# Node update of a two-layer graph network: each transfer over 125 partitions issued as one over 112 and one over 13

## The chip, the cores and the metric

The program runs on 1 core of one Trainium2 chip. Its engines are named as the profile names them: PE (TensorE, with its weight loads as PEld), DVE (VectorE), ACT (ScalarE), POOL (GpSimd) and SP (SyncE), each with a sequencer that works through its own list of instructions. Transfers here are issued by SP, ACT and POOL and are carried out by 16 DMA engines of the core. The metric is device time in microseconds (us), the median of the runs.

## The reference

A graph has N = 12500 nodes with 128 features each and 412500 directed edges (`src`, `dst`, sorted by `dst`). Two layers are computed, each followed by a residual and a layer norm:

```python
def _L0_gnn_ref(x, f_ij, rcut_ij, pairlist, ...):
    h = x @ w_in + b_in                                # [N, 64]
    Wij = (ssp(f_ij @ w_f1 + b_f1) @ w_f2 + b_f2) * rcut_ij[:, None]
    agg = jax.ops.segment_sum(h[idx_j] * Wij, idx_i, num_segments=n_atoms)
    return ssp(agg @ w_o1 + b_o1) @ w_o2 + b_o2        # [N, 128]

def _L1_gnn_ref(x, edge_index, W, b, gamma, beta):
    xw = x @ W
    dinv = rsqrt(deg)                                  # deg: edges into a node, plus its own loop
    out = segment_sum(xw[src] * (dinv[src] * dinv[dst])[:, None], dst) + b
    return relu(batch_norm(out, gamma, beta))

x = _layernorm(x + _L0_gnn_ref(...), axis=-1)
x = _layernorm(x + _L1_gnn_ref(...), axis=-1)
```

`ssp(v)` is softplus(v) - log 2.

## The kernel before

`program` runs five blocks one after the other: `setup` (x @ w_in, digits of the indices, degrees), `filter_layer` (edges of layer 0), `node_update`, `graph_layer` (edges of layer 1) and `norm_and_store`. The change touches `node_update` (L1847) alone. It stands between the sum over the edges of layer 0 and the gathering of layer 1.

Its work is cut by nodes. NP = 125 partitions hold NC = 100 nodes each (node = 100 p + c), and a batch g takes B = 4 of the 100 columns, so 500 nodes; there are NB = 25 batches. For each batch these steps are made:

- `load` (SP, L1893): 4 columns of the summed messages `agg_sum` to `agg[s]`, 125 partitions x 256 numbers of 4 bytes.
- `turn_agg` (PE, L1981), `copy_agg` (ACT, L2039), `hidden` (PE, L1996), `abs_relu` and `exp_ln` (ACT, L2050 to L2057), the sum `hid` (DVE, L2134) and `output` (PE, L1965): the two dense layers.
- residual and layer norm: DVE L2122, L1801, L1808, L1811, then the root on ACT (`norm_root`, L1817 and L1819), then `norm_rows` (DVE, L1826), which writes `xn[s]`.
- `store_x` (SP, L1898): `xn[s]` to the table `x1_tab`, 125 x 512 numbers. The profile writes this table as x_tab. `norm_rows` of batch g + 2 writes the same buffer and so waits for this store (`x1_stored[s]`).
- `turn_x` (PE, L1973), `copy_x` (ACT, L2045), `times_w` (PE, L1989), `scale_y` (ACT, L2064, four instructions, writes `yb[s]`), `high_part` (ACT, L2071): y = x1 @ W times dinv, and its first bfloat16 part. `high_part` also issues the store of `yb[s]` to `y_tab` from ACT (L2072), 125 x 512 numbers. `scale_y` two batches on waits for it.
- `split_y` (POOL, L1942 and L1945) with `mid_part` (ACT, L2077) makes the two other bfloat16 parts, and `store_parts` (SP, L1903) writes the three parts to `y_parts`, 125 x 1536 numbers of 2 bytes.
- `turn_y` (PE, L2002) and a copy (DVE, L2138) keep y turned in SBUF.

The order is written out by hand. `staged_wide` (L137) calls each engine's `stage` for k = -3 to 26, and hands it the batches k - 2 to k + 3, so that batches overlap; buffers with `[s]` are double. The 18 stages in the middle stand in a hardware loop of two stages a pass. In a stage SP issues, in this order, `load` of batch k + 3 (after PE has turned the old one), `store_parts` of batch k - 2 (after POOL's L1945) and `store_x` of batch k - 1. A wait at the head of SP's list holds up all behind it.

Before the stages SP loads the two degree rows (L1889, L1890); DVE L2110, ACT L2023 and DVE L2113 make dinv of them, and SP stores it (L1908). After the stages SP waits for its last stores, ACT for those of `y_tab`; then all engines meet at the end of the block, and `graph_layer` begins (first transfer L2221).

Three places outside `node_update` already issue a pair of 112 and 13 partitions (`WIDE` = 112): L384, L445 and L446 in `setup`, and one place in `filter_layer`.

Of the kernel before, what the change touches and what calls it, by code (L numbers as in the profile page):

```python
# [36 lines left out]
N, E = 12500, 412500  # L37
D, F, R = 128, 64, 32
# [11 lines left out]
B = 4  # L50
# [35 lines left out]
REST = BT - sum(SEG)  # L86
SEG_FROM = (201, 299)
WIDE = 112
X_USED = 5858
MROW = 3 * F + 2  # L90
HA, HB = 13, 8
# [1755 lines left out]
def node_update(nc, m, io):  # L1847
# [21 lines left out]
    with ExitStack() as ctx:  # L1869
# [16 lines left out]

        @block.sync
        def _(sp):
            sp.dma_start(m.dinv[:, :], m.deg_tab[0, 0:N].rearrange("(p c) -> p c", p=NP)).then_inc(deg_in, 16)  # L1889
            sp.dma_start(deg2, m.deg_tab[1, 0:N].rearrange("(p c) -> p c", p=NP)).then_inc(deg_in, 16)  # L1890

            def load(q, s):
                sp.dma_start(agg[s], m.agg_sum[0:N, :].rearrange("(p c) d -> p (c d)", p=NP)[:, bass.ds(q * (B * F), B * F)]  # L1893
                             ).then_inc(tabs_in[s], 16)

            def store_x(q, s):
                sp.wait_ge(norm.normed, ready(q, 2))
                sp.dma_start(m.x1_tab.rearrange("(p c) d -> p (c d)", p=NP)[:, bass.ds(q * (B * D), B * D)],  # L1898
                             xn[s]).then_inc(x1_stored[s], 16)

            def store_parts(q, s):
                sp.wait_ge(y_low, ready(q, 1))
                sp.dma_start(m.y_parts[0:N, :].rearrange("(p c) d -> p (c d)", p=NP)[:, bass.ds(q * (B * 3 * D), B * 3 * D)],  # L1903
                             yp[s].rearrange("p t n d -> p (t n d)")).then_inc(parts_stored[s], 16)
            load(0, 0)
            load(1, 1)
            sp.wait_ge(dinv_steps, 2)
            sp.dma_start(m.dinv_tab.rearrange("(p c) -> p c", p=NP), m.dinv[:, :]).then_inc(dinv_stored, 16)  # L1908

            def stage(at):  # L1910
                if at[3] and not (isinstance(at[3][0], int) and at[3][0] < 2):
                    g, s, _ = at[3]
                    sp.wait_ge(agg_turned, free(g))
                    load(g, s)
                if at[-2]:
                    store_parts(*at[-2][:2])
                if at[-1]:
                    store_x(*at[-1][:2])
            staged_wide(sp, NB, stage)
            sp.wait_ge(parts_stored[0], 16 * (NB // 2 + 2))  # L1920
            sp.wait_ge(parts_stored[1], 16 * (NB // 2 + 1))
            sp.wait_ge(x1_stored[0], 16 * (NB // 2 + 2))
            sp.wait_ge(x1_stored[1], 16 * (NB // 2 + 1))
            sp.wait_ge(dinv_stored, 16)

        @block.gpsimd
        def _(pool):
# [26 lines left out]
        @block.tensor  # L1954
        def _(pe):
            pe.sem_inc(agg_turned, 2)
            pe.sem_inc(out_made, 2)
            pe.sem_inc(x_turned, 2)
            pe.sem_inc(y_turned, 2)

            def output(g, s):
                pe.wait_ge(hid_done, ready(g, 1))
                pe.wait_ge(res_done, free(g))
                for t in range(B):
                    mm = pe.matmul(ps_o[:, D * t:D * t + D], hid[s][:, NP * t:NP * t + NP], m.wo2_s[:, :],  # L1965
                                   start=True, stop=True)
                mm.then_inc(out_made, 1)

            def turn_x(g, s):
                pe.wait_ge(norm.normed, ready(g, 2))  # L1970
                pe.wait_ge(xT_copied, free(g))
                for t in range(B):
                    tr = pe.transpose(ps_xT[:, NP * t:NP * t + NP], xn[s][:, D * t:D * t + D],  # L1973
                                      m.ident[0:NP, 0:NP])
                tr.then_inc(x_turned, 1)

            def turn_agg(g, s, turn):
                pe.wait_ge(tabs_in[s], 16 * turn + 16)
                pe.wait_ge(agg_copied, free(g))
                for t in range(B):  # L1980
                    tr = pe.matmul(ps_a[:, NP * t:NP * t + NP], agg[s][:, F * t:F * t + F], m.ident[0:NP, 0:NP],  # L1981
                                   start=True, stop=True)
                tr.then_inc(agg_turned, 1)

            def times_w(g):
                pe.wait_ge(xT_copied, ready(g, 1))
                pe.wait_ge(y_scaled, free(g))
                for t in range(B):
                    mm = pe.matmul(ps_y[:, D * t:D * t + D], xT[:, NP * t:NP * t + NP], m.W_s[:, :],  # L1989
                                   start=True, stop=True)  # L1990
                mm.then_inc(y_made, 1)

            def hidden(g):
                pe.wait_ge(agg_copied, ready(g, 1))
                pe.wait_ge(ln_made, free(g))
                pe.matmul(ps_h, m.wo1_s[:, :], aggT, start=True, stop=True).then_inc(hid_made, 1)  # L1996

            def turn_y(g, s):
                pe.wait_ge(y_scaled, ready(g, 1))
                pe.wait_ge(yT_copied, free(g))  # L2000
                for t in range(B):
                    tr = pe.transpose(ps_yT[:, NP * t:NP * t + NP], yb[s][:, D * t:D * t + D], m.ident[0:NP, 0:NP])  # L2002
                tr.then_inc(y_turned, 1)

            def stage(at):
                if at[1]:
                    turn_agg(*at[1])
                if at[-2]:
                    turn_y(*at[-2][:2])
                if at[-1]:  # L2010
                    turn_x(*at[-1][:2])
                if at[0]:
                    output(*at[0][:2])
                if at[1]:
                    hidden(at[1][0])
                if at[-1]:
                    times_w(at[-1][0])
            staged_wide(pe, NB, stage)

        @block.scalar  # L2020
        def _(act):
# [4 lines left out]
            act.sem_inc(ln_made, 1)  # L2026
            act.sem_inc(xT_copied, 1)
            act.sem_inc(y_scaled, 1)
            act.sem_inc(y_stored[0], 16)
            act.sem_inc(y_stored[1], 16)  # L2030
            act.sem_inc(parts_stored[0], 16)
            act.sem_inc(parts_stored[1], 16)
            act.wait_ge(dinv_steps, 2)

            def copy_agg(g):
# [22 lines left out]

            def scale_y(g, s, turn):
                act.wait_ge(y_made, ready(g, 0))  # L2060
                act.wait_ge(y_stored[s], 16 * turn + 16)
                act.wait_ge(y_turned, free(g))
                for t in range(B):
                    last = nc.scalar.activation(yb[s][:, D * t:D * t + D], ps_y[:, D * t:D * t + D], ACT.Copy,  # L2064
                                                scale=m.dinv[:, bass.ds(g * B + t, 1)])
                last.then_inc(y_scaled, 1)

            def high_part(g, s, turn):
                act.wait_ge(y_scaled, ready(g, 1))
                act.wait_ge(parts_stored[s], 16 * turn + 16)  # L2070
                nc.scalar.copy(yp[s][:, :, 0, :], yb[s].rearrange("p (t d) -> p t d", t=B)).then_inc(y_high, 1)  # L2071
                act.dma_start(m.y_tab[0:N, :].rearrange("(p c) d -> p (c d)", p=NP)[:, bass.ds(g * (B * D), B * D)],  # L2072
                              yb[s]).then_inc(y_stored[s], 16)

            def mid_part(g, s):
                act.wait_ge(y_left, ready(g, 0))
# [17 lines left out]
                if at[-1]:  # L2094
                    high_part(*at[-1])
            staged_wide(act, NB, stage)
            act.wait_ge(y_stored[0], 16 * (NB // 2 + 2))
            act.wait_ge(y_stored[1], 16 * (NB // 2 + 1))

        @block.vector  # L2100
        def _(dve):
            dve.sem_inc(x1_stored[0], 16)
            dve.sem_inc(x1_stored[1], 16)
            dve.sem_inc(norm.normed, 2)
            dve.sem_inc(hid_done, 1)
            dve.sem_inc(res_done, 1)
            dve.sem_inc(yT_copied, 1)
            dve.wait_ge(deg_in, 32)

            nc.vector.scalar_tensor_tensor(m.dinv[:, :], m.dinv[:, :], 1.0, deg2, ALU.add, ALU.add).then_inc(dinv_steps, 1)  # L2110
            nc.vector.memset(m.arena[:, N:NT], 0.0)
# [3 lines left out]
            def stage(at):  # L2115
                if at[0]:
                    g, s, turn = at[0]
                    dve.wait_ge(x_biased, ready(g, 0))
                    dve.sem_inc(norm.waited, 1)
                    dve.wait_ge(out_made, ready(g, 2))  # L2120
                    rows_here = m.xs_flat[:, bass.ds(g * (B * D), B * D)]
                    nc.vector.tensor_tensor(rows_here, rows_here, ps_o, ALU.add).then_inc(res_done, 1)  # L2122
                    dve.wait_ge(res_done, ready(g, 1))
                    norm_measure(nc, dve, m, norm, g, s)
                    dve.wait_ge(x1_stored[s], 16 * turn + 16)
                    dve.sem_inc(norm.waited, 1)
                    dve.wait_ge(x_turned, free(g))
                    dve.sem_inc(norm.waited, 1)
                    norm_rows(nc, dve, m, norm, g, s, xn[s])
# [677 lines left out]
```

## Time and profile before

| | us |
|---|---|
| median of 3 runs | 7513.93 |
| the 3 runs | 7498.69, 7516.11, 7513.93 |
| the profiled execution, its own time | 7511.49 |
| its span | 7509.8 |
| `node_update` in it, from its first transfer to the first of the next block | 4954.2 to 5206.0 |

| engine | busy us | share of the span |
|---|---|---|
| PE | 5888.8 | 78% |
| PEld | 4261.6 | 57% |
| DVE | 5381.3 | 72% |
| ACT | 3602.2 | 48% |
| POOL | 5249.8 | 70% |

These shares are means over the five blocks. The node update is 252 of the 7510 us, so what the change is worth must be read from this stretch alone. In timeline rows the columns are start, duration (both us), engine, line and operation, and in brackets the idle time before the row and what ended it. SPq, ACTq and POOLq are the engines' sequencers, which issue the transfers.

### The profile page before, as it was taken

The page shows a single profiled execution, that of the slowest core. Times are in us where ns is not written, and L with a number is a line of the kernel's source. Part 1 is how long each engine was busy: PE and PEld are TensorE (multiplying, and loading weights), DVE is VectorE, ACT ScalarE, POOL GpSimd, SP SyncE. Part 2 cuts the span into 40 slices and gives each one's busy share as a digit, 9 for nine tenths or more (in the row PEclk, how much of TensorE's full clock was granted, in tenths as well). Part 3 has the DMA queues.
Part 4 walks back from the last instruction along what each step waited for, and adds up shares of the span by engine and source line. Part 5 has one row for each costly group of instructions (what it writes and reads, how often), then busy time and mean ns, then how long its engine had stood idle before and what let it go on. Part 6 is the DMA issues. An engine that isn't in the chain of part 4 may idle for free. (4 is left out here: it accounts for less than half of the span.)

```text
span 7509.8 us, 155131 instructions
## 1 busy us (share of the span) xinstructions
PE 5888.8 (78%) x41800; PEld 4261.6 (57%) x41800; DVE 5381.3 (72%) x14198; ACT 3602.2 (48%) x5657; POOL 5249.8 (70%) x5375
## 2 busy tenths in 40 slices
PE   7777777777777888878777774666999999999994
PEld 6555555555555666666555553554666666666662
DVE  7766767677677888888888884445777777777774
ACT  2555555555555555555555552044333333333334
POOL 4677777777777777777777775534777777777770
PEclk5666666666666667676667776677999999999995
DMA  4222222111113333333333335744222222222222
GB/s 127 79 83 82 84 84 69 55 56 54 55 55 89 111 114 115 110 118 94 93 96 93 93 89 157 248 133 152 77 76 76 77 77 77 76 76 76 76 77 74
DMA packets 512098, 695.12 MB, mean 93 GB/s; under 512 B 255299, under 2 KB 367645, under 8 KB 510879
## 3 DMA queue, kind: packets, MB, share of 16 engines
q1 hardware_dynamic: 317008, 347.69, 16.3%
q0 software_dynamic: 181376, 321.40, 14.5%
q10 hardware_dynamic: 13498, 24.07, 1.0%
q14 instruction: 192, 1.56, 0.1%
q8 instruction: 24, 0.39, 0.0%
HBM read 450.80 MB, written 241.85 MB: 92 GB/s over the span
## 5 line engine op out<-in xcount | busy, mean ns | idle before, releaser
L1688 POOL DMA_INDIRECT msg_tab<-big x3224 | 3318.4, 1029 | 1076.3 <-issue 1076.0
L2239 POOL DMA_INDIRECT big<-y_parts,big x1616 | 1589.2, 983 | 547.7 <-issue 485.5
L2320 ACT CAST big<-ps 128x980 bf16<-128x980 f32 x804 | 783.9, 975 | 1272.3 <-PE ps L2268 1269.6
L2280 PE MATMUL ps<-big 128*128 128x384 bf16 x6566 | 1196.4, 326 | 0.2 <-ACT big L2320 0.2
L2372 DVE TENSOR_SCALAR big<-big,dstF 128x343 bf16<-128x343 f16 (+2 forms) x3216 | 981.9, 338 | 238.5 <-PE ps L2268 235.5
L1187 PEld LDWEIGHTS ps<-big 128*128 128x128 f32 x3224 | 651.4, 300 | 432.9 <-ACT big L1376 432.9
L1187 PE MATMUL ps<-big 128*128 128x128 f32 x3224 | 764.0, 412 | 154.6 <-ACT big L1376 154.6
L1381 ACT CAST big<-big 128x512 bf16<-128x512 f32 x403 | 249.2, 618 | 1213.4 <-DMA msg_tab<-big 1213.0
L1491 DVE TENSOR_TENSOR big<-big 128x512 f32<-128x512 f32 x403 | 279.2, 693 | 762.6 <-ACT big L1381 759.9
L2280 PEld LDWEIGHTS ps<-big 128*128 128x128 bf16 x6566 | 580.5, 97 | 347.9 <-issue 1.0
L1487 DVE TENSOR_REDUCE big<-big 128x8 f32<-128x784 f32 x403 | 637.7, 1582 | 13.7
L1206 PE MATMUL ps<-big 128*128 128x128 f32 x3224 | 632.8, 357 | 0.0
L1206 PEld LDWEIGHTS ps<-big 128*128 128x128 f32 x3224 | 540.9, 254 | 137.6 <-issue 137.6
L1229 PE MATMUL ps<-big 128*128 128x192 bf16 x2037 | 309.8, 324 | 386.4 <-DVE big L1531 386.4
L1197 PEld LDWEIGHTS ps<-big 128*128 128x128 bf16 x9672 | 570.2, 130 | 5.1
L1179 PE MATMUL ps<-big 2*128 2x512 bf16 x806 | 339.0, 512 | 283.0 <-ACT big L1365 283.0
L1197 PE MATMUL ps<-big 128*128 128x64 bf16 x9672 | 554.3, 234 | 0.0
L1229 PEld LDWEIGHTS ps<-big 128*128 128x128 bf16 x2037 | 253.4, 154 | 420.8 <-issue 240.8
L2371 DVE TENSOR_SCALAR big<-big,srcF 128x128 bf16<-128x128 f16 x1608 | 418.8, 260 | 78.3 <-PE ps L2268 72.2
L1369 ACT ACTIVATE big<-big 128x1024 bf16<-128x1024 bf16 x403 | 425.8, 1057 | 63.6 <-ACT big L1365 40.2
L1365 ACT ACTIVATE big<-ps,big 128x1024 bf16<-128x1024 f32 x403 | 441.1, 1095 | 0.0
L2254 PE MATMUL ps<-big 128*128 128x128 bf16 x4848 | 308.6, 221 | 150.8 <-DMA big<-y_parts,big 140.7
(289 smaller groups left out, 10740.7 us busy)
## 6 DMA issues: line engine op xcount, KB each, us to landing
arena<-msg_tab SPq DMA_DIRECT2D x97, 727.5 KB, 4.6
big<-msg_tab SPq DMA_DIRECT2D x97, 630.5 KB, 4.1
big<-in_edge_attr SPq DMA_DIRECT2D x403, 128.0 KB
msg_tab<-big POOLq DMA_INDIRECT x3224
big<-msg_tab SPq DMA_DIRECT2D x97, 388.0 KB, 3.4
msg_tab<-big SPq DMA_DIRECT2D x97, 291.0 KB
big<-y_parts,big POOLq DMA_INDIRECT x1616
big<-h_parts SPq DMA_DIRECT2D x403, 48.0 KB
```

Source lines behind the costliest of these rows:

```text
L1187: mm = pe.matmul(ps_hid[:, P * q:P * q + P], m.w1_s[:, q % 2, :], attrT[:, P * (q // 2):P * (q // 2) + P], start=True, stop=True)
L1197: mm = pe.matmul(ps_row[:, F * j:F * j + F], pick[s][:, P * j:P * j + P], hwin[s][:, F * n:F * n + F], start=(n == 0), stop=(n == 2))
L1206: mm = pe.matmul(ps_filt[:, P * q:P * q + P], hid[s][:, P * q:P * q + P], m.w2_s[:, :], start=False, stop=(q == J // 2 - 1), skip_group_ch ...
L1229: mm = pe.matmul(ps_seg, hots[:, :, r], seg[s][:, r, 0:3 * F], start=(r == 0), stop=(r == n - 1))
L1365: nc.scalar.activation(far, ps_dst, ACT.Abs, bias=m.negwin[:, bass.ds(g, 1)]).then_inc(far_done, 1)
L1369: nc.scalar.activation(pick[s], far, ACT.Relu, bias=1.0, scale=-1.0, accum_out=count[s]).then_inc(pick_done, 1)
L1487: nc.vector.tensor_reduce(rank[s], prod.rearrange("p h j -> p j h"), AX.X, ALU.add).then_inc(rank_done, 1)
L1688: nc.gpsimd.indirect_dma_start(out=m.msg_tab[:, :], out_offset=bass.IndirectOffsetOnAxis(ap=sidx[s][:, j:j + 1], axis=0), in_=row[s][:, j, ...
L2239: nc.gpsimd.indirect_dma_start(out=m.grow[s][:, 3 * D * j:3 * D * j + 3 * D], out_offset=None, in_=m.y_parts[:, :], in_offset=bass.Indirec ...
L2280: mm = pe.matmul(ps_rows, m.cnt[h][:, a, :], m.y_part[:, HALF * h + a, :], start=(h == 0 and a == 0), stop=(h == 1 and a == HALF - 1))
L2320: nc.scalar.copy(m.cnt[h][:, :, SLOTS * i:SLOTS * i + SLOTS].rearrange("p h (a w) -> p h a w", a=2), ps_cnt[i % 2][:, :, 0:SIDE * HALF].re ...
L2372: last = nc.vector.tensor_scalar(hot_cols(i, t), m.iota_half[:, 0:width_m[t]], 512.0 * h, m.dstF[:, bass.ds(at, 1)], ALU.add, ALU.is_equal)
```

## The change

All transfers of `node_update` that go over 125 partitions are issued as two, partitions 0 to 111 and 112 to 124. Both add 16 to the same semaphore, so every count that these semaphores are compared with is doubled. Nothing else is changed; the final loads and stores of `norm_and_store`, which also go over 125 partitions, stay as they are.

```diff
+PIECES = ((0, WIDE), (WIDE, NP))
...
-            sp.dma_start(m.dinv[:, :], m.deg_tab[0, 0:N].rearrange("(p c) -> p c", p=NP)).then_inc(deg_in, 16)
-            sp.dma_start(deg2, m.deg_tab[1, 0:N].rearrange("(p c) -> p c", p=NP)).then_inc(deg_in, 16)
+            for a, z in PIECES:
+                sp.dma_start(m.dinv[a:z, :], m.deg_tab[0, 0:N].rearrange("(p c) -> p c", p=NP)[a:z, :]).then_inc(deg_in, 16)
+                sp.dma_start(deg2[a:z, :], m.deg_tab[1, 0:N].rearrange("(p c) -> p c", p=NP)[a:z, :]).then_inc(deg_in, 16)
...
             def store_x(q, s):
                 sp.wait_ge(norm.normed, ready(q, 2))
-                sp.dma_start(m.x1_tab.rearrange("(p c) d -> p (c d)", p=NP)[:, bass.ds(q * (B * D), B * D)],
-                             xn[s]).then_inc(x1_stored[s], 16)
+                for a, z in PIECES:
+                    sp.dma_start(m.x1_tab.rearrange("(p c) d -> p (c d)", p=NP)[a:z, bass.ds(q * (B * D), B * D)],
+                                 xn[s][a:z, :]).then_inc(x1_stored[s], 16)
...
-            sp.wait_ge(x1_stored[0], 16 * (NB // 2 + 2))
+            sp.wait_ge(x1_stored[0], 32 * (NB // 2 + 2))
...
                 nc.scalar.copy(yp[s][:, :, 0, :], yb[s].rearrange("p (t d) -> p t d", t=B)).then_inc(y_high, 1)
-                act.dma_start(m.y_tab[0:N, :].rearrange("(p c) d -> p (c d)", p=NP)[:, bass.ds(g * (B * D), B * D)],
-                              yb[s]).then_inc(y_stored[s], 16)
+                for a, z in PIECES:
+                    act.dma_start(m.y_tab[0:N, :].rearrange("(p c) d -> p (c d)", p=NP)[a:z, bass.ds(g * (B * D), B * D)],
+                                  yb[s][a:z, :]).then_inc(y_stored[s], 16)
...
-                    dve.wait_ge(x1_stored[s], 16 * turn + 16)
+                    dve.wait_ge(x1_stored[s], 32 * turn + 32)
```

`load`, `store_parts` and the store of dinv are rewritten in the same way. On SP this is one stage of the loop before (the names are those of the tables; `big` is the SBUF arena that holds `agg`, `xn`, `yp` and `yb`):

```order
L1893 ISA
L1893 DMA big<-agg_sum 125x256
L1902 REGISTER_ALU
L1903 ISA
L1903 DMA y_parts<-big 125x1536
L1897 REGISTER_ALU
L1898 ISA
L1898 DMA x_tab<-big 125x512
```

and this is the same stage after the change:

```order
L1896 ISA
L1896 DMA big<-agg_sum 112x256
L1896 ISA
L1896 DMA big<-agg_sum 13x256
L1907 REGISTER_ALU
L1909 ISA
L1909 DMA y_parts<-big 112x1536
L1909 ISA
L1909 DMA y_parts<-big 13x1536
L1901 REGISTER_ALU
L1903 ISA
L1903 DMA x_tab<-big 112x512
```

The three transfers of a stage are six (the last of them, x_tab 13x512, follows the row that ends the piece). On ACT the end of a stage in the loop was, before:

```order
L2055 ACTIVATE big<-big 128x500
L2056 REGISTER_ALU
L2057 ACTIVATE big<-big,half 128x500
L2071 CAST big<-big 125x4x128
L2072 ISA
L2072 DMA y_tab<-big 125x512
```

and is, after:

```order
L2063 ACTIVATE big<-big 128x500
L2064 REGISTER_ALU
L2065 ACTIVATE big<-big,half 128x500
L2079 CAST big<-big 125x4x128
L2081 ISA
L2081 DMA y_tab<-big 112x512
L2081 ISA
L2081 DMA y_tab<-big 13x512
```

One transfer and one address instruction are added between the cast and the next stage's first copy. No instruction of PE, DVE, POOL or of ACT's arithmetic moves.

## Rows read from the trace of the kernel before

**Rows 1.** The stage's middle in one row: us, busy per engine, clock, DMA share, GB/s.

```profile
5010.00:5160.00 150.00, 116.09 (x569) 83.07 (x567) 87.33 (x271) 100.14 (x234) 60.79 (x51) 0.80 0.32 114
```

**Rows 2.** DMA share in tenths over 40 slices: 5197 to 5206, then 178 to 191.

```profile
DMA  3333333333334224223333333322210000000000
...
DMA  0057874100000677732000000000000869530000
```

**Rows 3.** Who waited for whom, 4940 to 5230: total us, times, longest.

```profile
DVE big L1826 <- DMA x_tab<-big: 35.4, 16, 4.7
```

**Rows 4.** Timeline of one stage, from ACT L2057 to the next.

```profile
5008.07 0.71 ACT L2057 ACTIVATE big<-big,half 128x500 f32<-128x500 f32 x1
...
5008.81 0.68 DVE L2134 TENSOR_TENSOR big<-big 128x500 f32<-128x500 f32 x1 [1.33 <-ACT big L2057]
5009.20 0.56 ACT L2039 COPY big<-ps 64x500 f32<-64x500 f32 x1
5009.55 1.14 PE L1965 MATMUL ps<-big 128*125 128x128 f32 x8 [0.89 <-DVE big L2134]
5010.61 1.10 PE L1996 MATMUL ps<-big 64*128 64x500 f32 x2
5010.76 0.62 ACT L2077 CAST big<-big 125x512 bf16<-125x512 f32 x1 [1.00 <-POOL big L1942]
...
5016.19 0.71 ACT L2057 ACTIVATE big<-big,half 128x500 f32<-128x500 f32 x1
```

**Rows 5.** Stages from L2064 to L2064, columns as in Rows 1.

```profile
5006.39:5014.51 8.12, 5.38 (x34) 3.87 (x34) 5.45 (x16) 5.99 (x15) 3.54 (x3) 1.00 0.32 109
5034.48:5042.59 8.11, 6.90 (x42) 5.06 (x40) 4.80 (x16) 6.06 (x15) 3.54 (x3) 0.90 0.32 114
5042.59:5051.56 8.97, 6.88 (x28) 4.74 (x29) 5.40 (x18) 5.97 (x14) 3.53 (x3) 0.71 0.32 102
5138.50:5150.90 12.40, 7.70 (x28) 5.57 (x29) 4.77 (x16) 6.07 (x14) 4.11 (x3) 0.64 0.33 117
```

**Rows 6.** ACT L2064 in the 3rd and the 22nd batch.

```profile
4998.28 1.14 ACT L2064 ACTIVATE big<-ps,big 125x128 f32<-125x128 f32 x4 [0.42 <-PE ps L1989]
...
5168.08 1.14 ACT L2064 ACTIVATE big<-ps,big 125x128 f32<-125x128 f32 x4 [0.42 <-PE ps L1989]
```

**Rows 7.** The end: SP's issues, then SP's own waits from 4940 to 5210.

```profile
5197.41 0.26 SPq L1903 DMA_DIRECT2D y_parts<-big  x1
5206.02 0.44 SPq L2221 DMA_DIRECT2D big<-in_src  x1
...
SPq L1869 <- DMA y_parts<-big: 3.6, 1, 3.6
SPq L1923 <- DMA x_tab<-big: 2.9, 1, 2.9
```

**Rows 8.** Transfers of the page with KB and median us from issue to landing.

```profile
arena<-msg_tab SPq DMA_DIRECT2D x97, 727.5 KB, 4.6
...
big<-msg_tab SPq DMA_DIRECT2D x97, 388.0 KB, 3.4
```

**Rows 9.** The start of the block.

```profile
4954.56 0.32 SPq L1890 DMA_DIRECT2D big<-deg_tab  x1
4956.83 1.30 DVE L2110 SCALAR_TENSOR_TENSOR big<-big 125x100 f32<-125x100 f32 x1 [18.83 <-DMA big<-deg_tab]
4959.90 1.90 PE L1981 MATMUL ps<-ident,big 125*64 125x125 f32 x8 [15.86 <-ACT L2024]
```

**Rows 10.** Issue of L2072 (125 partitions), of L445 (112, 13): ns min/median/max.

```profile
L2072 ACTq DMA_DIRECT2D y_tab<-big x25: 265/266/289, 4982.6 to 5193.4; - x25
L445 ACTq DMA_DIRECT2D h_tab<-big x50: 322/327/437, 67.7 to 191.1; - x50
```

**Rows 11.** Timeline of `setup`: two issues in a row on ACT.

```profile
178.42 0.33 ACTq L446 DMA_DIRECT2D h_parts<-big  x1
178.90 0.32 ACTq L445 DMA_DIRECT2D h_tab<-big  x1
```

More of the change, by code:

```diff
@@ L1888, in _ @@
         def _(sp):
-            sp.dma_start(m.dinv[:, :], m.deg_tab[0, 0:N].rearrange("(p c) -> p c", p=NP)).then_inc(deg_in, 16)
-            sp.dma_start(deg2, m.deg_tab[1, 0:N].rearrange("(p c) -> p c", p=NP)).then_inc(deg_in, 16)
+            for a, z in PIECES:
+                sp.dma_start(m.dinv[a:z, :], m.deg_tab[0, 0:N].rearrange("(p c) -> p c", p=NP)[a:z, :]).then_inc(deg_in, 16)
+                sp.dma_start(deg2[a:z, :], m.deg_tab[1, 0:N].rearrange("(p c) -> p c", p=NP)[a:z, :]).then_inc(deg_in, 16)
             def load(q, s):
-                sp.dma_start(agg[s], m.agg_sum[0:N, :].rearrange("(p c) d -> p (c d)", p=NP)[:, bass.ds(q * (B * F), B * F)]
-                             ).then_inc(tabs_in[s], 16)
+                for a, z in PIECES:
+                    sp.dma_start(agg[s][a:z, :],
+                                 m.agg_sum[0:N, :].rearrange("(p c) d -> p (c d)", p=NP)[a:z, bass.ds(q * (B * F), B * F)]
+                                 ).then_inc(tabs_in[s], 16)
             def store_x(q, s):
                 sp.wait_ge(norm.normed, ready(q, 2))
-                sp.dma_start(m.x1_tab.rearrange("(p c) d -> p (c d)", p=NP)[:, bass.ds(q * (B * D), B * D)],
-                             xn[s]).then_inc(x1_stored[s], 16)
+                for a, z in PIECES:
+                    sp.dma_start(m.x1_tab.rearrange("(p c) d -> p (c d)", p=NP)[a:z, bass.ds(q * (B * D), B * D)],
+                                 xn[s][a:z, :]).then_inc(x1_stored[s], 16)
             def store_parts(q, s):
                 sp.wait_ge(y_low, ready(q, 1))
-                sp.dma_start(m.y_parts[0:N, :].rearrange("(p c) d -> p (c d)", p=NP)[:, bass.ds(q * (B * 3 * D), B * 3 * D)],
-                             yp[s].rearrange("p t n d -> p (t n d)")).then_inc(parts_stored[s], 16)
+                for a, z in PIECES:
+                    sp.dma_start(
+                        m.y_parts[0:N, :].rearrange("(p c) d -> p (c d)", p=NP)[a:z, bass.ds(q * (B * 3 * D), B * 3 * D)],
+                        yp[s].rearrange("p t n d -> p (t n d)")[a:z, :]).then_inc(parts_stored[s], 16)
             load(0, 0)
@@ L1907, in _ @@
             sp.wait_ge(dinv_steps, 2)
-            sp.dma_start(m.dinv_tab.rearrange("(p c) -> p c", p=NP), m.dinv[:, :]).then_inc(dinv_stored, 16)
+            for a, z in PIECES:
+                sp.dma_start(m.dinv_tab.rearrange("(p c) -> p c", p=NP)[a:z, :], m.dinv[a:z, :]).then_inc(dinv_stored, 16)
             def stage(at):
@@ L1919, in _ @@
             staged_wide(sp, NB, stage)
-            sp.wait_ge(parts_stored[0], 16 * (NB // 2 + 2))
-            sp.wait_ge(parts_stored[1], 16 * (NB // 2 + 1))
-            sp.wait_ge(x1_stored[0], 16 * (NB // 2 + 2))
-            sp.wait_ge(x1_stored[1], 16 * (NB // 2 + 1))
-            sp.wait_ge(dinv_stored, 16)
+            sp.wait_ge(parts_stored[0], 32 * (NB // 2 + 2))
+            sp.wait_ge(parts_stored[1], 32 * (NB // 2 + 1))
+            sp.wait_ge(x1_stored[0], 32 * (NB // 2 + 2))
+            sp.wait_ge(x1_stored[1], 32 * (NB // 2 + 1))
+            sp.wait_ge(dinv_stored, 32)
         @block.gpsimd
@@ L1977, in turn_agg @@
             def turn_agg(g, s, turn):
-                pe.wait_ge(tabs_in[s], 16 * turn + 16)
+                pe.wait_ge(tabs_in[s], 32 * turn + 32)
                 pe.wait_ge(agg_copied, free(g))
@@ L2028, in _ @@
             act.sem_inc(y_scaled, 1)
[L2029 to L2032, printed above, removed]
+            act.sem_inc(y_stored[0], 32)
+            act.sem_inc(y_stored[1], 32)
+            act.sem_inc(parts_stored[0], 32)
+            act.sem_inc(parts_stored[1], 32)
             act.wait_ge(dinv_steps, 2)
@@ L2060, in scale_y @@
                 act.wait_ge(y_made, ready(g, 0))
-                act.wait_ge(y_stored[s], 16 * turn + 16)
+                act.wait_ge(y_stored[s], 32 * turn + 32)
                 act.wait_ge(y_turned, free(g))
@@ L2069, in high_part @@
                 act.wait_ge(y_scaled, ready(g, 1))
-                act.wait_ge(parts_stored[s], 16 * turn + 16)
+                act.wait_ge(parts_stored[s], 32 * turn + 32)
                 nc.scalar.copy(yp[s][:, :, 0, :], yb[s].rearrange("p (t d) -> p t d", t=B)).then_inc(y_high, 1)
-                act.dma_start(m.y_tab[0:N, :].rearrange("(p c) d -> p (c d)", p=NP)[:, bass.ds(g * (B * D), B * D)],
-                              yb[s]).then_inc(y_stored[s], 16)
+                for a, z in PIECES:
+                    act.dma_start(m.y_tab[0:N, :].rearrange("(p c) d -> p (c d)", p=NP)[a:z, bass.ds(g * (B * D), B * D)],
+                                  yb[s][a:z, :]).then_inc(y_stored[s], 16)
             def mid_part(g, s):
@@ L2096, in _ @@
             staged_wide(act, NB, stage)
-            act.wait_ge(y_stored[0], 16 * (NB // 2 + 2))
-            act.wait_ge(y_stored[1], 16 * (NB // 2 + 1))
+            act.wait_ge(y_stored[0], 32 * (NB // 2 + 2))
+            act.wait_ge(y_stored[1], 32 * (NB // 2 + 1))
         @block.vector
         def _(dve):
-            dve.sem_inc(x1_stored[0], 16)
-            dve.sem_inc(x1_stored[1], 16)
+            dve.sem_inc(x1_stored[0], 32)
+            dve.sem_inc(x1_stored[1], 32)
             dve.sem_inc(norm.normed, 2)
@@ L2107, in _ @@
             dve.sem_inc(yT_copied, 1)
-            dve.wait_ge(deg_in, 32)
+            dve.wait_ge(deg_in, 64)
             nc.vector.scalar_tensor_tensor(m.dinv[:, :], m.dinv[:, :], 1.0, deg2, ALU.add, ALU.add).then_inc(dinv_steps, 1)
```

## The prediction, made before the changed kernel was run

> **What bounds the kernel now.** I read the share of the DMA engines first, then the waits, then the timeline of one stage, and last the end and the start of the block.
>
> In the 150 us in the middle of the node update the 16 DMA engines are busy for 0.32 of the time and move 114 GB/s [rows 1]. That looks like two thirds of room. But the share is the same 0.32 or 0.33 in stages of 8.11, 8.12, 8.97 and 12.40 us [rows 5]; a share that does not fall when a stage gets longer is a limit, and 5 of 16 engines are 0.31. The slices say it too: while the last stores drain, the digit is 3 in nearly every slice until they end. In `setup`, where ACT issues pairs of 112 and 13 partitions, it reaches 5 to 8 whenever there is something to move [rows 2]. So a transfer over 125 partitions works on about 5 engines, and these are full. The Trainium skill, "DMA: Bandwidth & Descriptors", section on why a DMA increments its semaphore by 16, gives a rule for this: a transfer from SP or ACT uses the largest number of engines up to 16 that divides its partitions. By it 125 gives 5, 112 gives 16 and 13 gives 13; the trace agrees with 5 by its 0.32.
>
> One batch moves 128 + 256 + 256 + 384 KB (the four shapes are in the text on the kernel), 1.02 MB; at 114 GB/s that is 9.0 us, and a stage takes 8.94 us on the mean: 19 stages from 4998.28 to 5168.08, 169.80 us [rows 6]. So the transfers are the pace of the stage's middle. What stands still for it is DVE's L1826, which overwrites `xn[s]` and waited 35.4 us in 16 of 25 batches for a store of x, up to 4.7 us [rows 3].
>
> Under that pace there is a second one. From ACT's L2057 over DVE L2134, PE L1965, the residual and the norm on DVE, the root on ACT, L2064 and L2055 to the next L2057 is a ring through three engines; it took 5016.19 - 5008.07 = 8.12 us where no store was waited for [rows 4]. No engine is full in it (ACT 5.99 of 8.12 us, [rows 5]). The ring is 8.12 us if PE's part runs at the high clock; where the granted clock was 0.71 on the mean (so partly at 1.2 instead of 2.4 GHz) it was 8.97 us, with next to no wait for a store [rows 5]. These two alternate in the pieces of the trace without a wait for x: 8.11, 8.97.
>
> **The change part by part.**
>
> *The middle.* A transfer's bytes stay the same, but they spread over about 16 and 13 engines instead of 5. The most loaded engine then carries 7 + 1 = 8 partitions' rows instead of 25, so what took 9.0 us a batch takes 8 / 25 of it, 2.9 us, against a stage of over 8 us. Even if the spread were only over 10 engines it would be 4.5 us. The wait of L1826 goes, in all 16 cases. What is late next is the ring above, at 8.12 or 8.97 us. I take the mean of the two, 8.54: a clock that falls without any wait for a store will fall again. 19 x 8.54 = 162.3 us, 7.5 less than 169.8. Bounds: all 19 at 8.12 give 154.3 (15.5 less), all at 8.97 give 170.4 (0.6 more). The three last stages also wait for stores, but have less work and more gaps; 1 us less there, between 0 and 2.
>
> *The end.* The last store of y_parts is issued at 5197.41. SP then waits 2.9 and 3.6 us, until 5197.67 + 6.5 = 5204.2, and the next block's first issue stands 1.8 us later [rows 7]. With 16 engines the nearest row is a transfer of 388 KB over 128 partitions, 3.4 us from issue to landing [rows 8]; the small piece is issued 0.48 us after the large one [rows 11]. That gives 5197.41 + 0.48 + 3.4 = 5201.3, 2.9 us earlier. The row of 727 KB, 4.6 us, gives 1.7; without the second issue's delay it is 3.4.
>
> *The start.* DVE waits for the degree rows until 4956.83, 2.27 us after the second issue at 4954.56; behind it hang ACT's root and table load, and PE starts only then [rows 9]. Four issues instead of two move the last by 2 x 0.48 = 0.96 us. The two small pieces may land faster than 2.27 us; I take a loss of 0.7, between 0 and 1.
>
> *The added issues.* An issue of L2072 takes 0.27 us; one of a 112 or 13 piece takes 0.33 us on ACT [rows 10], and with its address instruction the next stands 0.48 us behind [rows 11]. On SP that makes six of 0.48 us, 2.9 of 8.5 us; SP otherwise only waits. Behind `store_parts` on SP's list stand `store_x` and `load`; both go out later by 0.5 to 1 us, and x then lands in some 4 us instead of over one stage, so nobody waits. On ACT the added 0.48 us stands ahead of L2039, which starts 0.39 us after L2134 does and ends at 9.76. Its two readers are later than that anyway: ACT's next, L2077, waits 1.00 us for POOL, and PE's L1996 starts at 10.61 behind L1965 [rows 4]. So 0.85 us of cover hide 0.48 us: cost 0. Without that cover it is 0.48 a stage, 24 x 0.48 = 11.5 us.
>
> *Sum.* 7.5 + 1 + 2.9 - 0.7 = 10.7 us less. The profiled execution took 7511.5 us, so 7500.8; the median of the runs stands 2.4 us above that execution, so 7503.
>
> **The rivals.**
>
> *The clock holds.* Were the long gaps of PE behind a waiting L1826 what lets the clock fall, it would stay high and all stages take 8.12: 15.5 + 2 + 3.4 - 0.7 = 20.2 less, 7494. For it: the slowest stage shown, 12.40 us, has a clock of 0.64. Against it: it fell to 0.71 in a stage of 8.97 us with hardly a wait [rows 5].
>
> *Nothing gained.* If two transfers are no faster than one, because the same engines serve both and each has its own fixed time, the middle stays at 8.94, the end too, and the start's 0.7 are lost: 7515. Against it stands the digit of 5 to 8 for such pairs in `setup` [rows 2]. The Trainium skill, same page, section of rules for kernel authors, says of two transfers to separate partition halves not to bother, since both use the same 16 engines. By that rule the whole change would be a loss of issue time; here no run shows it, and a transfer that reaches only 5 engines is outside what it assumes.
>
> *ACT's second issue comes onto the ring (slower).* The place is L2039. If it starts over 0.85 us later than now, PE's L1996 and POOL's partner L2077 follow it, and the stage grows by the 0.48 us of the issue. With the longer gaps PE's clock then stays at the lower mean, so 8.97 + 0.48 = 9.45 a stage: 19 x 9.45 = 179.6, 9.8 more, less 2.9 at the end, plus 0.7: 7.6 more, 7522. Against it: the issue record of L2072 stands beside L2057's execution, so ACT's sequencer runs ahead of its arithmetic. It decides where the cover of 0.85 us is less than the time that the sequencer is really held up.
>
> **How the numbers follow.** The forecast has a chance of 0.70, the clock that holds 0.13, nothing gained 0.08, the slower case 0.09. Less than 0.3%, 22.5 us, can't be told from no change here: the three runs alone span 17 us. The largest gain that I can work out, 15.5 + 2 + 3.4 = 20.9 us, is below that, so "within 0.3%" holds nearly everything. Faster by more needs most of that gain and a low measurement: 0.10. Slower by more needs a loss of 22.5 us, for which I have no mechanism but the third rival with a high measurement: 0.03. Same 0.87. The range runs from 7490 (the clock holds, and a few us of scatter) to 7517 (nothing gained, and the scatter); the slower case is left out of it in the main.
>
> **What the profile after would show.** DMA share in the middle still near 0.32 (same bytes in nearly the same time) but no longer flat: high in bursts, low between, and lower in a long stage. The wait of L1826 for x_tab gone, and those for ACT's root in its place. Stages of 8.12 and 8.97 us, none of 10 or more, and 19 of them in about 162 us. SP's two last waits together about 3.5 instead of 6.5 us. DVE's first sum some 0.7 us later after the block's first issue. I am wrong if L1826 still waits for stores by more than a few us, if a stage without any wait for a transfer is longer than 9 us, or if L2039 moves onto the ring.

## The result, and the profile after

| 15 runs each, on the same chips | before | after |
|---|---|---|
| median, us | 7497.76 | 7480.26 |
| lowest to highest | 7476.18 to 7516.11 | 7469.63 to 7498.75 |
| profiled execution, span | 7509.8 | 7493.3 |

The ratio is 0.9978, 95% interval [0.9968, 0.9988]: 16.5 us less, between 9 and 24. Run again later, the same kernel gave 7480.73 against 7492.31, ratio 0.9982 [0.9972, 0.9991], 13.5 us less. Both are within the 0.3% that the text ahead calls no change, but many runs tell them from it. The forecast of 10.7 us less lies in both intervals. The forecast time failed: 7480.26 lies outside 7490 to 7517. The kernel before itself stood 16 us lower in 15 runs, at 7497.76, than in the three runs shown, at 7513.93.

The middle of the node update first: us, busy time of PE, PEld, DVE, ACT and POOL, granted clock, DMA share, GB/s. It answers to [rows 1].

```profile
5000.00:5150.00 150.00, 118.46 (x595) 86.86 (x594) 89.09 (x277) 107.08 (x246) 60.12 (x51) 0.80 0.38 118
```

The DMA share over 40 slices, before (5010 to 5160) and after (5000 to 5150):

```profile
DMA  3333333333333333333333233333333333333323
...
DMA  2262532606253261435332262535332262534332
```

The digits run from 0 to 6, where before they stood at 3. Three stages of it, columns as above, against [rows 5]:

```profile
5000.49:5008.60 8.11, 7.64 (x42) 5.97 (x40) 4.60 (x15) 6.19 (x14) 3.54 (x3) 0.77 0.27 82
...
5087.44:5095.56 8.12, 5.38 (x34) 3.87 (x34) 5.46 (x17) 6.10 (x15) 3.54 (x3) 1.00 0.41 127
5103.67:5113.16 9.49, 7.40 (x28) 5.25 (x29) 5.48 (x19) 6.07 (x14) 3.53 (x3) 0.65 0.47 145
```

The share is no longer the same in every stage: 0.27, 0.41 and 0.47. It is highest in the long stage, and not lower there, as the prediction had it. Of the 19 stages ten take 8.10 to 8.13 us, one 7.95 and one 8.57, and seven 9.27 to 9.56; these seven have a granted clock of 0.62 to 0.69, so most of the time at 1.2 GHz. A stage can have the clock low for a part of it, 0.77 in the first row, and still take 8.11. The longest before was 12.40. The waits from 4930 to 5230 (total us, times, longest), then SP's own:

```profile
DVE big L1827 <- ACT big L1820: 16.8, 25, 1.0
...
SPq L1870 <- DMA y_parts<-big: 1.8, 1, 1.8
```

The wait for the x store, 35.4 us [rows 3], is gone; DVE's L1827 (it was L1826) waits for ACT's root in all 25 batches. SP's two last waits, 2.9 and 3.6 us [rows 7], are one of 1.8. The third and 22nd `scale_y` [rows 6], then the end:

```profile
4990.95 1.12 ACT L2072 ACTIVATE big<-ps,big 125x128 f32<-125x128 f32 x4
...
5154.97 1.12 ACT L2072 ACTIVATE big<-ps,big 125x128 f32<-125x128 f32 x4
...
5184.09 0.76 SPq L1909 DMA_DIRECT2D y_parts<-big  x2
5188.19 0.44 SPq L2230 DMA_DIRECT2D big<-in_src  x1
```

The 19 stages take 5154.97 - 4990.95 = 164.0 us (169.8 before). From the last store's issue to the next block it is 4.1 us (8.6 before). Last, the start [rows 9], and ACT around its two issues [rows 4]:

```profile
4948.66 0.36 SPq L1892 DMA_DIRECT2D big<-deg_tab  x1
...
4950.20 1.08 DVE L2119 SCALAR_TENSOR_TENSOR big<-big 125x100 f32<-125x100 f32 x1 [17.98 <-DMA big<-deg_tab]
...
5105.35 0.71 ACT L2065 ACTIVATE big<-big,half 128x500 f32<-128x500 f32 x1
5105.56 0.32 ACTq L2081 DMA_DIRECT2D y_tab<-big  x1
...
5106.12 0.32 ACTq L2081 DMA_DIRECT2D y_tab<-big  x1
5106.60 0.57 ACT L2047 COPY big<-ps 64x500 f32<-64x500 f32 x1
...
5010.28 0.71 ACT L2065 ACTIVATE big<-big,half 128x500 f32<-128x500 f32 x1
...
5011.85 0.57 ACT L2047 COPY big<-ps 64x500 f32<-64x500 f32 x1 [0.35 <-issue]
```

The first copy of the next stage starts 1.25 us after L2065 at 5105, but 1.57 at 5010; from there on it alternates between 1.25 and 1.51. Before, it was 9.20 - 8.07 = 1.13, in every stage of the loop. So the second issue costs 0.12 us in one stage and 0.38 in the next, and the ring is at 8.12 us as it was.

The block cut at the same five places in every profile, from the starts of its first transfer, of `scale_y` in batches 1, 3, 22 and 25, and of the next block's first transfer:

| kernel | ahead of it | start | 2 stages | 19 stages | 3 stages | end | block | behind it |
|---|---|---|---|---|---|---|---|---|
| before | 4954.2 | 26.6 | 17.5 | 169.8 | 24.1 | 13.8 | 251.8 | 2303.8 |
| before, again (e10) | 4920.8 | 27.4 | 16.2 | 169.9 | 23.9 | 15.7 | 253.1 | 2299.4 |
| after | 4947.4 | 27.4 | 16.2 | 164.0 | 23.9 | 9.3 | 240.8 | 2305.1 |
| after, again (e1) | 4937.9 | 27.4 | 17.1 | 162.7 | 23.9 | 9.3 | 240.5 | 2306.2 |
| cut at 115 (e2) | 4950.6 | 26.6 | 17.5 | 161.0 | 23.5 | 14.7 | 243.2 | 2309.2 |
| after, last block too (e4) | 4926.8 | 27.4 | 16.2 | 163.9 | 23.9 | 9.3 | 240.7 | 2296.2 |
| x alone (e5) | 4927.3 | 27.4 | 16.2 | 163.9 | 23.5 | 12.6 | 243.6 | 2300.3 |
| y_parts alone (e6) | 4926.1 | 27.4 | 16.3 | 163.9 | 23.5 | 10.2 | 241.2 | 2303.0 |
| after, 4 pieces on ACT (e7) | 4941.5 | 26.6 | 17.5 | 164.6 | 23.9 | 9.3 | 242.0 | 2303.9 |
| after, added matmuls (e8) | 4929.5 | 24.2 | 17.1 | 154.0 | 21.9 | 9.3 | 226.5 | 2302.3 |
| before, added matmuls (e9) | 4925.9 | 25.9 | 16.2 | 166.4 | 22.3 | 16.5 | 247.2 | 2303.0 |
| all gains (e11) | 4931.8 | 25.8 | 16.2 | 154.1 | 21.9 | 9.3 | 227.4 | 2296.2 |

### The profile page after: what moved, and what is told of

It reads as the page before. It is cut to its first block and busy times, and to the rows that moved or that the text cites. A ratio compares the mean times of both kernels' runs of the same rounds, so it can differ in the third digit from the quotient of the medians.

```text
span 7493.3 us, 155378 instructions
## 1 busy us (share of the span) xinstructions
PE 5866.3 (78%) x41800; PEld 4245.0 (57%) x41800; DVE 5382.0 (72%) x14198; ACT 3603.5 (48%) x5657; POOL 5241.8 (70%) x5375
## 5 line engine op out<-in xcount | busy, mean ns | idle before, releaser
L1188 PEld LDWEIGHTS ps<-big 128*128 128x128 f32 x3224 | 643.1, 297 | 430.0 <-ACT big L1377 430.0
L1188 PE MATMUL ps<-big 128*128 128x128 f32 x3224 | 754.8, 408 | 152.9 <-ACT big L1377 152.9
L1207 PE MATMUL ps<-big 128*128 128x128 f32 x3224 | 621.3, 352 | 0.0
L1207 PEld LDWEIGHTS ps<-big 128*128 128x128 f32 x3224 | 530.2, 250 | 136.6 <-issue 136.6
L1486 DVE TENSOR_TENSOR big<-big,ps 128x784 f32<-128x784 bf16 x403 | 389.3, 966 | 56.9 <-PE ps L1213 56.7
```

Source lines behind the costliest of these rows:

```text
L1188: mm = pe.matmul(ps_hid[:, P * q:P * q + P], m.w1_s[:, q % 2, :], attrT[:, P * (q // 2):P * (q // 2) + P], start=True, stop=True)
L1207: mm = pe.matmul(ps_filt[:, P * q:P * q + P], hid[s][:, P * q:P * q + P], m.w2_s[:, :], start=False, stop=(q == J // 2 - 1), skip_group_ch ...
```

## The experiments

**The change again (e1_again).** No edit.

> The changed kernel once more. The theory (the gain is inside the node update, and the rest of the difference of the two profiles is scatter of code that did not change) expects again 10 to 12 us less from the first transfer of the node update to the first of the next block (251.8 before, 240.8 in the first profile after), and a stretch ahead of the block that differs from 4947 us by several us in either way. The rival, that the change also makes another block faster by some 6 us, expects the stretch ahead of the node update to stand at 4947 again, within 1 or 2 us, against 4954 before.

7480.73 us against 7492.31. The block took 240.5 us, as in the first profile. The stretch ahead of it moved by 9.5 us between two profiles of one kernel. So the first profiles' other 6.9 us, ahead of the block, can't be put down to the change.

**The kernel before again (e10_before).** No edit.

> The kernel before, unchanged, as one more kernel beside itself: a ratio of 1 with its interval shows what the comparison can tell, and its profile shows how far the stretch ahead of the node update (4954.2 in the first profile; 4947, 4938, 4951 and 4927 in profiles of later kernels, with the same code there) moves by itself. The theory (the part of the difference outside the node update is scatter) expects a ratio of 1.000 within 0.001 and a stretch between 4925 and 4960; the rival, that the cut also makes the stretch ahead of it faster, expects 4950 or more. The block should be 250 to 253 us, with the wait for x stores at 30 us or more.

Ratio 0.9999 [0.9990, 1.0008]. The stretch ahead of the block was 4920.8 us, the shortest of all profiles, without any cut. The block has its old shape:

```profile
DVE big L1826 <- DMA x_tab<-big: 32.7, 15, 3.0
```

The rival of a gain ahead of the block expected 4950 us or more here, so it fails: the same code spans 33 us there from profile to profile. Single profiles can't exclude a gain of a few us in that stretch. The block itself varies by about 1 us.

**Cut at 115 (e2_115) and at 113 (e3_113).**

```diff
-PIECES = ((0, WIDE), (WIDE, NP))
+PIECES = ((0, 115), (115, NP))
```

> The same two transfers each, cut at 115 instead of 112: 115 and 10 partitions. The theory (a transfer uses the largest number of DMA engines up to 16 that divides its partitions) gives 5 and 10 engines, so the first five still carry 24 of 25 rows: the middle of the node update is as slow as before, 19 stages in 165 to 170 us, L1827 waits for x stores again (25 us and more), the block takes 250 to 253 us, and the time is that of before within 4 us. The rival (two transfers are faster than one wherever they are cut, since they overlap) gives the time of the changed kernel: a block of 241 us.

> Cut at 113: 113 and 12 partitions. 113 has no divisor but 1 and itself, so by the theory the large piece runs on one DMA engine. Five full engines moved 114 GB/s, 22.8 each; 0.93 MB a batch on one of them is 40.6 us, 25 batches 1015 us, against some 210 before: the node update takes 1000 to 1100 us and the kernel 8250 to 8400. The rival, that the share of engines follows the number of partitions roughly (113 is nearly 112), expects the time of the changed kernel, 7480 to 7500.

At 115 the time was 7482.57 against 7492.31, ratio 0.9988 [0.9978, 0.9998]. My expectation of 250 to 253 us was wrong: the block took 243.2. The middle (columns as before), SP's last waits, its last issues, and the DMA share from 5184 to 5194; the last row is the changed kernel's share from 5184 to 5190:

```profile
5010.00:5150.00 140.00, 107.50 (x568) 78.98 (x568) 85.46 (x265) 102.00 (x235) 56.94 (x49) 0.85 0.40 120
...
SPq L1931 <- DMA x_tab<-big: 4.0, 1, 4.0
SPq L1870 <- DMA y_parts<-big: 3.1, 1, 3.1
...
5184.33 0.81 SPq L1909 DMA_DIRECT2D y_parts<-big  x2
5193.77 0.44 SPq L2230 DMA_DIRECT2D big<-in_src  x1
...
DMA  3333237654343333333333221100000000000000
...
DMA  0000009999978751000000000000000000299011
```

No L1827 waits for a store here, and the 19 stages took 161.0 us. But the end is 14.7 us, as long as before: the last store drains at a digit of 3, so through about five engines, where the changed kernel's is over in some 1.5 us, mostly at 7 to 9. Only a real spread helps the end.

For the middle this run does not decide between the theory and its rival, by which two transfers are faster than one wherever they are cut. My expectation was wrong by its own numbers too: 24 of 25 rows at 114 GB/s are 8.6 us a batch, so 163 us for 19 stages, and not 165 to 170. One row in 25 less on the first five engines may have been enough for the middle; that is my reading, and no run here takes that row away without a second transfer.

At 113 the kernel took 8182.54 us in one run, 690 more than the 7492.31 beside it. The block ran from 4953.00 to 5877.38, 924 us. Its middle, and its waits from 4954 to 5200:

```profile
5010.00:5150.00 140.00, 34.78 (x124) 24.75 (x124) 14.30 (x48) 24.28 (x56) 14.08 (x12) 0.51 0.08 28
...
DVE big L1827 <- DMA x_tab<-big: 168.6, 6, 40.0
```

28 GB/s at a share of 0.08, little over one engine of 16 (0.0625): the 113 partitions went through one, the 12 through more. A batch took 924 / 25 = 37 us, less than the 40.6 that I worked out, and block and kernel stayed under my 1000 to 1100 and 8250 to 8400 us: with 114 of 125 rows the one engine moved some 25 GB/s (an estimate: 0.93 MB in 37 us), more than a fifth of 114. The rival that counts partitions roughly is rejected, and so is the one that two transfers are faster wherever they are cut. The Trainium skill, "DMA: Bandwidth & Descriptors", section on why a DMA increments its semaphore by 16, has the largest divisor up to 16 as the number of engines; 125 and 113 behave as it says (5 and 1) by their shares of 0.32 and 0.08, and 115 (5) by the digit of 3 at its end.

**One transfer cut at a time (e5_xonly, e6_parts).** Before, with this for the x store alone, and the like for y_parts alone:

```diff
-                sp.dma_start(m.x1_tab.rearrange(...)[:, ...], xn[s]).then_inc(x1_stored[s], 16)
+                for a, z in PIECES:
+                    sp.dma_start(m.x1_tab.rearrange(...)[a:z, ...], xn[s][a:z, :]).then_inc(x1_stored[s], 16)
```

> The kernel before with one edit: only the store of x goes as 112 and 13 partitions. The cut at 115 took the wait away with 24 of 25 rows still on the first five engines, so I now expect that the middle needs only a few per cent less on these five. Here they carry 128 + 256 + 384 KB over 5 and 256 KB x 8 / 125, 170 KB each instead of 205: no wait of L1826 for the x store, 19 stages in 161 to 165 us. The end stays, since y_parts still drains through five engines: 13 to 14.7 us from the last L2064 to the next block. The start stays at 26.6. Block 242 to 246 us. The rival (the wait went at 115 because the small piece's engines took the load off in some other way, and what counts is every transfer being cut) expects the wait to stay at 20 us or more and a block over 247.

> The kernel before with one edit: only the store of y_parts goes as 112 and 13 partitions. Load on the first five engines 128 + 256 + 256 KB over 5 and 384 KB x 8 / 125, 153 KB each instead of 205. The theory expects all of the gain, and not the start's loss: start 26.6, 19 stages in 161 to 165 us, the end at 9.3 to 10.5 us instead of 13.8, block 239 to 243 us, the time of the changed kernel or a little under it (7475 to 7485). The rival, that the end's gain comes from all stores together being spread (the x and y stores ahead of it in the queues), expects an end of 12 us or more.

x alone: 7466.14 against 7481.42, 0.9977 [0.9968, 0.9987]; y_parts alone: 7471.43, 0.9985 [0.9975, 0.9994]. Both lose the wait for x wholly, and both have 163.9 us in the middle, like the change. SP's last waits, x alone first:

```profile
SPq L1870 <- DMA y_parts<-big: 5.0, 1, 5.0
SPq L1925 <- DMA x_tab<-big: 0.4, 1, 0.4
```

```profile
SPq L1870 <- DMA y_parts<-big: 2.4, 1, 2.4
```

The end is 12.6 us with x alone (a little under my 13 to 14.7), 10.2 with y_parts alone, 9.3 with all. Between the timed ratios of these two and of the whole change the intervals overlap; no order of them is shown. By the block, 241.2 us against 240.5 to 240.8, the cut of y_parts alone gives nearly all. The start was 27.4 us in both, not the 26.6 that I expected with whole degree rows.

**Four issues on ACT (e7_act4).** The change, with

```diff
-                for a, z in PIECES:
+                for a, z in ((0, 48), (48, 96), (96, WIDE), (WIDE, NP)):
                     act.dma_start(m.y_tab...)
```

> The changed kernel, with the y_tab store that ACT issues cut into four (48, 48, 16 and 13 partitions) instead of two. It tests the cover that hid the added issue on ACT: 0.85 us by the profile before, of which the first added issue took 0.48 (L2047 moved by about 0.1 us). Two issues more bring the sum to 1.44 us, over the cover: a stage grows by 0.3 to 0.6 us where the clock is high (8.4 to 8.7 instead of 8.12), the 19 stages take 168 to 174 us and the block 246 to 252. The rival (ACT's sequencer runs further ahead than that) expects 8.12 and 164 us as in the changed kernel.

7482.56 against 7494.19, 0.9983 [0.9974, 0.9992]. The 19 stages took 164.6 us, not 168 to 174. The sequencer's issues and ACT's next copy:

```profile
5100.29 0.71 ACT L2065 ACTIVATE big<-big,half 128x500 f32<-128x500 f32 x1
...
5101.00 1.28 ACTq L2081 DMA_DIRECT2D y_tab<-big  x3
5102.45 0.57 ACT L2047 COPY big<-ps 64x500 f32<-64x500 f32 x1 [0.94 <-issue]
```

L2047 is 2.16 us behind L2065 here and 2.50 in every other stage, instead of 1.25 and 1.51, so two more issues hold up ACT's list by 0.9 to 1.0 us. Three stages took 8.39 to 8.45 us and one 8.57; the short ones beside them stayed at 8.12. The changed kernel has one of 8.57 too, and 162.7 to 164.0 us for the 19 in three profiles, so a growth of the sum is not clear of scatter. What failed in the expectation is the price: against the kernel before, three added issues moved L2047 by 1.03 and 1.37 us, and not by 1.44 in every stage.

**The clock (e8_fill, e9_fill_before).** Four matmuls a stage on PE whose result nobody reads, on top of the change and of the kernel before:

```diff
                     turn_agg(*at[1])
+                    for _ in range(4):
+                        pe.matmul(ps[:, 6, 0:D], m.wo2_s[:, :], m.W_s[:, :], start=True, stop=True)
```

> The changed kernel, and in each stage four more matmuls on PE behind the turning of agg, of two constant tiles into a PSUM bank that nobody reads (1.1 us at the high clock, in a gap of 1.7 us in which PE waits for scale_y). It asks whether the second pace, the stages of 9.5 instead of 8.12 us, is the clock falling in PE's gaps. If so, most stages are 8.12 and the 19 of them take 154 to 158 us instead of 163 to 164, the block 232 to 237. The rival (the clock falls there whatever PE does, or the extra work at the low clock costs more than it gives) expects 19 stages in 164 us or more, with slow stages of 10 us.

> The kernel before, transfers whole, with the four added matmuls of constant tiles per stage on PE. It holds the two limits apart: with the high clock the ring is 8.12 us a stage, so if five full DMA engines set the pace as well, the wait of L1826 for the x store must grow and take back what the clock gives: 19 stages in 164 to 169 us, wait of 35 us and more, block 240 to 250 us. The rival (the store waits are a small matter, and the clock is what made the mean 8.94) expects 19 stages in 155 to 159 us, near the 154.0 of the cut and filled kernel.

On top of the change: 7453.82 against 7481.42, 0.9960 [0.9947, 0.9974]. Of the 19 stages 18 took 8.10 to 8.13 us and the last 7.95; the block took 226.5, less than the 232 to 237 that I expected. The middle:

```profile
5010.00:5150.00 140.00, 107.15 (x674) 80.67 (x672) 89.62 (x265) 100.88 (x236) 58.41 (x50) 0.95 0.42 127
```

PE has a fifth more matmuls and a clock of 0.95 instead of 0.80. On top of the kernel before: 7486.22 against 7494.19, 0.9989 [0.9980, 0.9998], 166.4 us for the 19 stages:

```profile
5010.00:5150.00 140.00, 114.42 (x663) 85.29 (x662) 86.16 (x266) 96.64 (x226) 57.89 (x48) 0.89 0.32 118
...
5004.97:5045.52 40.55, 32.63 (x214) 24.47 (x214) 26.94 (x80) 30.21 (x70) 17.67 (x15) 1.00 0.33 123
...
DVE big L1826 <- DMA x_tab<-big: 29.9, 14, 3.6
```

The clock is high here too, at 0.89, but the DMA share is the flat 0.32 again and the stores are waited for (30 us, not the 35 and more that I expected). The same four matmuls give 10 us in the middle once the transfers are cut, and 3.5 while they are whole. The other way round, the cut gives 5.8 us in the middle without them and 12.4 with them. Both limits are real, and each hides the other.

The second row is five stages of 8.11 us in a run: with whole transfers and at the same share of 0.33, the five engines moved 123 GB/s, a batch in 8.3 us. So the 114 GB/s of the kernel before is a mean, and not the most that five engines can move. At that rate 24 of 25 rows would take 8.0 us (an estimate), less than the ring's 8.12, which fits the wait that the cut at 115 took away. Why the rate differs from stage to stage stays open.

**The last block (e4_tail), and all together (e11_best).** The change, with the loads of x1 in `norm_and_store` in the same pieces; e11 adds the four matmuls.

```diff
-                act.dma_start(m.xs_flat[:, ...], x1_rows[:, ...]).then_inc(x1_in, 16)
+                for a, z in PIECES:
+                    act.dma_start(m.xs_flat[a:z, ...], x1_rows[a:z, ...]).then_inc(x1_in, 16)
...
-            dve.wait_ge(x1_in, 80)
+            dve.wait_ge(x1_in, 160)
```

> The changed kernel, and beside it the five loads of x1 in the last block in the same pieces of 112 and 13 partitions. Before, these 6.4 MB take from 7340 to about 7391 us on five full DMA engines, and for as long the small loads of dinv (one partition each, so on the first of the engines) come in pairs every 6.8 us; once the loads are done a pair takes 3.6 us. With the loads done in under 20 us I expect some four or five pairs more at 3.6 us: 12 to 18 us less than the changed kernel, near 7465. The rival (the small loads are slow for another reason, their own round trip, or the large loads now crowd the first engine more than before) expects no gain, or a loss of some us.

> The changed kernel with both edits that gained: the pieces also for the five loads of x1 in the last block, and the four added matmuls of constant tiles per stage. They lie in different blocks, so the gains should add: node update 226 to 228 us, stretch behind it 2293 to 2298 us, and against the kernel before 12 (cut) + 14 (clock) + 9 to 15 (last block) = 35 to 41 us less, a ratio of 0.9945 to 0.9955. The rival is that the gains overlap, through the clock that the next block starts with, and the sum stays under 30 us.

e4: 7465.27 against 7492.31, 0.9965 [0.9955, 0.9974]: 15 us under the changed kernel that ran beside it. The stretch behind the node update took 2296.2 us, 9 to 10 less than after the change alone (and 3 less than its shortest without this edit, 2299.4); where the rest of the 15 us lies isn't shown. The first 30 us and the next 30 of the last block, the changed kernel first:

```profile
7323.00:7353.00 30.00, 14.74 (x16) 4.37 (x16) 9.37 (x14) 1.28 (x1) 0.00 (x0) 0.54 0.31 125
7353.00:7383.00 30.00, 18.73 (x22) 5.60 (x22) 13.89 (x22) 0.00 (x0) 0.00 (x0) 0.50 0.22 89
```

```profile
7301.00:7331.00 30.00, 12.15 (x12) 2.98 (x12) 6.78 (x10) 1.28 (x1) 0.00 (x0) 0.50 0.89 214
7331.00:7361.00 30.00, 29.61 (x33) 9.03 (x34) 21.92 (x33) 0.00 (x0) 0.00 (x0) 0.50 0.01 1
```

The big loads are over in one stretch, at a share of 0.89; PE loses a little there and is then busy for 29.6 of 30 us. e11: 7459.04 against 7494.19, 0.9951 [0.9939, 0.9963], 35 us less. Its block takes 227.4 us and the stretch behind it 2296.2, so the gains add. Its ratio is the lowest of all, but the interval overlaps with that of the added matmuls alone (e8).

## Why the prediction was right in its steps and wrong in its time

- **What bounded the stage**: right. The flat share of 0.32 was five full engines, and the cut took all waits of L1826. Two of the arguments were weak. That a batch's bytes at 114 GB/s take 9.0 us, near the stage's 8.94, shows nothing: a mean rate over whole stages gives back the mean stage whatever bounds it, and e9 has 123 GB/s at the same share. And a share "lower in a long stage" did not come: it was 0.47 in a stage of 9.49 us and 0.27 in one of 8.11. Nor did it stay near 0.32: it was 0.38 at 118 GB/s, against 0.32 at 114, so the engines are busy some 15% longer for the same bytes in two pieces.
- **The middle**, 7.5 us less: measured 5.8, and 7.1 in the second profile. The ring was read rightly. That the mean came out at 8.6 us, near the forecast 8.54, is in part luck: the slow stages are of 9.5 us and not 8.97, but they are 7 of 19 and not every second one. Half of the stages at 9.5 would have been 19 x 8.81 = 167.4 us, 2.4 less. The 8.97, and that the two alternate, rested on few stages without a wait. By the prediction's own sign of being wrong, a stage over 9 us without any wait for a transfer, this step failed.
- **The end**, 2.9 us less: measured 4.5, and 6.4 against the second profile of before. The last store landed 5184.85 + 1.8 - 5184.09 = 2.6 us after its first issue, where I had put 3.9 by the row of a load of 388 KB.
- **The start**, 0.7 us more: no cost is shown. 26.6 and 27.4 us both occur, with the degree rows whole and cut (before and e10; e2 and after). DVE started 2.84 us after the block's first issue instead of 2.62. In the profiles without added matmuls a start of 26.6 us stands with 17.5 for the two first stages, and one of 27.4 with 16.2 to 17.1, cut or whole; so these two columns can't be read by themselves.
- **The three last stages**, 1 us less: 0.2. The two first, which I left alone, gave 1.3 in the first pair of profiles and nothing against e10.
- **The added issues**, 0: right. One takes 0.12 or 0.38 us of the cover, and not 0.48, and with three of them most short stages are still of 8.12 us (e7).
- **The sum**, 10.7 us less: the block took 240.5 to 240.8 us after and 251.8 to 253.1 before, 11 to 12 us less. The timed differences of 13.5 and 16.5 us hold this in their intervals; what they may hold beyond it, the experiments can't place.
- **The failed step** is "the median of the runs stands 2.4 us above that execution, so 7503", and the range with "a few us of scatter" around it. The median of before was 7497.8 in 15 runs and 7492.3, 7481.4 and 7494.2 in later comparisons. The three later comparisons ran on three different chips. With 7497.8 in place of 7513.9 the same sum gives 7487, in 7474 to 7501, and 7480 lies in it. The three runs shown already spanned 17 us; a forecast in absolute time needed a range for the level of before, some 15 us either way, wider than that for the change.
- **The rivals**: the clock did not hold by itself (8.6 us a stage), but it can be held (e8). "Nothing gained" fell with the block. ACT's issue did not come onto the ring.

## What to carry to other kernels

Compare the DMA share of short and long stages: a share that stays the same at some fraction k of 16 is a queue on k engines, not room. The rest of the argument, that the share must then fall in long stages once the limit is gone, did not hold here: bursts can fall into the long stages. Then choose the number of partitions of a transfer by its divisors; 112 and 13 instead of 125 costs one issue, and some 15% more busy time of the DMA engines. When a bound is only a few per cent above the next one, taking it away gives those per cent and no more, and in the middle of this block a cut of one transfer was worth as much as that of all. And time a kernel several times before a forecast in absolute time: its level is a term of the sum like any other.

## What the runs showed of the hardware that was not expected

- The cut at 115, which leaves 24 of 25 rows on the five full engines if the divisor rule holds, removed every wait for x stores, 33 to 35 us of them, though the mean GB/s rose only from 115 to 120. Why that little was enough is not shown.
- One DMA engine carried a stage almost alone at 28 GB/s in all, some 25 of them its own by the rows it held (an estimate); each of the five full ones moved 114 / 5 = 23 in the kernel before.
- Four idle matmuls of 1.1 us a stage raised PE's clock from 0.80 to 0.95 and shortened a stage from 8.6 to 8.1 us on the mean. The slow stages of the changed kernel, 9.27 us and more, had a clock of 0.62 to 0.69 each; with the added matmuls no stage of the middle was below 0.90.
- A second issue of the same length (0.32 us) moved ACT's next copy by 0.12 us in one stage and by 0.38 in the next. What makes them differ is not shown.
